# Splitting the top-8 router into four pieces spread over three feed-forward blocks

### What does this kernel compute?

```python
def _L0_ffn_ref(x, W1, W2, ln_g, ln_b, router_W, router_b, raw_U, raw_V, gamma):
    r_raw = _layernorm(x_flat, ln_g, ln_b) @ router_W.T + router_b     # 512 router columns
    r = jnp.clip(r_raw, -TAU, TAU)
    alpha = jax.nn.softplus(r)
    phi, idx = jax.lax.top_k(alpha, TOP_K)                             # TOP_K = 8
    S_sum = jnp.sum(phi, axis=-1, keepdims=True)
    Z = phi / (S_sum + EPS) * jnp.tanh(S_sum)
    h_lat = jnp.einsum('nd,nkd->nk', x_flat, U_sel)
    dyn = jnp.einsum('nk,nkd->nd', h_lat * Z, V_sel).reshape(B, S, D) * gamma
    static = (jax.nn.gelu(x_flat @ W1.T, approximate=False) @ W2.T).reshape(B, S, D)
    return static + dyn

x = x + ga * _L0_attn_ref(h, ...)
h = _layernorm(x, axis=-1) * (1 + cb) + sb
x = x + gb * _L0_ffn_ref(h, ...)       # x: (16, 2048, 1024), hidden size 4096
```

### Which lines change?

The generator gets one more `yield` in each router half, between the softplus and top-8 chain and the product with U. The four pieces are emitted as follows: the chain of half 0 after block 4; the rest of half 0 and the chain of half 1 after block 5; the rest of half 1 after block 6. Before, both halves stood after block 4. Both table loads are now emitted in both halves, two more per tile.

```diff
-            if hf == 0:
-                preload_tab(6)
+            preload_tab(6)
             s(lambda e: e.activation(tokA[:], stg32[:, 1, :], AF.Exp), ["stg32:1"], ["tokA"])
...
-            if hf == 1:
-                preload_tab(10)
+            preload_tab(10)
             v(lambda e: e.tensor_scalar(colb[:, 3:4], colb[:, 2:3], -1.0, 1.0, ALU.mult, ALU.add),
...
             v(lambda e: e.scalar_tensor_tensor(tokA[:], stg32[:, 1, :], phib[:, 7:8], stg32[:, 1, :],
                                                ALU.is_ge, ALU.mult),
               ["stg32:1", "phib"], ["tokA"])
+            yield
             for dc in range(8):
                 t_mm(aTOK[:, 0:NB], hffnt[:, par, dc, tsl], ut[:, dc, :],
...
-            pump(2)
+            pump({0: 2, 1: 2, 2: 2, 3: 2, 4: 1, 5: 2, 6: 1, 7: 0}[w])
```

### What does the profiler show before the change?

How to read it: one execution, slowest core, us unless ns; L and a number is a source line. 1 busy time by engine, 2 the same in 40 slices (tenths; PEclk the granted TensorE clock), 3 DMA queues, 4 the chain that set the end, 5 groups by cost and what they waited for, 6 DMA issues and landing times.

```text
span 2952.4 us, 39656 instructions; the slowest of 8 cores (2929.3 to 2952.4 us)
## 1 busy us (share of the span) xinstructions
PE 1949.7 (66%) x13023; PEld 1412.4 (48%) x13040; DVE 819.6 (28%) x2100; ACT 576.4 (20%) x934; POOL 184.6 (6%) x352
## 2 busy tenths in 40 slices
PE   7774413132777776777767676868686867777776
PEld 7773401020555454554545454646364645554555
DVE  0003021241424232323232424242323324242410
ACT  0000000221222222222221212122222222222211
POOL 0000002020000000000000000000000000000000
PEclk9999996565887788888878788889797978887888
DMA  4432762298222323222232322222232322323123
GB/s 118 116 112 63 52 57 35 43 137 118 82 78 76 88 68 90 69 86 72 83 75 79 72 76 75 83 68 87 65 94 69 90 72 87 86 79 86 58 79 93
DMA packets 138724, 237.23 MB, mean 80 GB/s; under 512 B 21886, under 2 KB 57854, under 8 KB 133916
## 3 DMA queue, kind: packets, MB, share of 16 engines
q1 hardware_dynamic: 100124, 169.03, 20.7%
q0 software_dynamic: 33792, 55.18, 10.4%
q10 hardware_dynamic: 4608, 10.49, 3.0%
HBM read 246.79 MB, written 25.17 MB: 92 GB/s over the span
## 4 chain that ended last, share of the span: by engine, by line
PE 47%; DMA 19%; DVE 17%; issue 6%; ACT 5%; DVEq 4%; POOL 1%; ACTq 1%; SPq 0%; POOLq 0%
PE pbig L300 34%; PE pout L300 11%; DMA w2tw<-w2bf_scr 7%; DVEq L77 3%; DMA xt<-xT 3%; DVE sqb L951 2%; DMA outT<-x3st 2%; DVE rhs L858 2%; DVE hffnt L959 2%; DMA sqb<-wext_scr 2%; DMA wext_scr<-wcolb 1%; DMA stg<-RWT 1%; DMA w2tw<-wmod 1%; DMA xtb<-xT 1%; ACT sqb L965 1%
## 5 line engine op out<-in xcount | busy, mean ns | idle before, releaser
L300 PE MATMUL pbig<-hffnt,w1t 128*128 128x256 bf16 x4096 | 580.0, 310 | 37.4 <-ACT gelut L1086 37.4
L300 PEld LDWEIGHTS pbig<-hffnt,w1t 128*128 128x128 bf16 x4096 | 445.6, 111 | 167.8 <-issue 68.4
L300 PE MATMUL pout<-gelut,w2tw 128*128 128x256 bf16 x4096 | 480.6, 276 | 41.8 <-DMA w2tw<-w2bf_scr 29.2
L300 PEld LDWEIGHTS pout<-gelut,w2tw 128*128 128x128 bf16 x4096 | 403.2, 99 | 103.3 <-issue 52.1
L1086 ACT ACTIVATE gelut<-pbig 128x256 bf16<-128x256 f32 x512 | 195.5, 385 | 1123.2 <-PE pbig L300 1122.3
L300 PE MATMUL pbig<-ut,hffnt 128*128 128x512 bf16 x256 | 114.3, 626 | 212.8 <-DVE tokA L1032 212.8
L1108 DVE SCALAR_TENSOR_TENSOR x3st<-pout,vecs,x2t 128x256 f32<-128x256 f32 x128 | 56.1, 479 | 520.8 <-PE pout L300 466.2
L312 ACT ACT_TABLE_LOAD x132 | 169.4, 1283 | 3.4 <-PEq L174 1.1
L300 PEld LDWEIGHTS pbig<-ut,hffnt 128*128 128x128 bf16 x256 | 33.0, 138 | 284.3 <-issue 284.3
L300 PE MATMUL pbig<-rhs,m_sb 128*128 128x256 bf16 x1024 | 135.0, 275 | 19.0 <-DVE x2t L911 19.0
L122 POOL DMA_DIRECT2D xtb<-xT x120 | 63.8, 531 | 1277.8 <-DVE sqb L951 847.4
(11 more groups left out here) (246 smaller groups left out, 1740.0 us busy)
## 6 DMA issues: line engine op xcount, KB each, us to landing
w2tw<-w2bf_scr SPq DMA_DIRECT2D x512, 256.0 KB, 2.7
xt<-xT SPq DMA_DIRECT2D x128, 128.0 KB, 2.5
outT<-x3st POOLq DMA_DIRECT2D x128, 128.0 KB, 2.6
w2tw<-wmod SPq DMA_DIRECT2D x8, 1024.0 KB, 6.1
w2tw<-wmod POOLq DMA_DIRECT2D x8, 1024.0 KB, 6.3
xt<-wmod ACTq DMA_DIRECT2D x8, 1024.0 KB, 6.3
w1t<-W1T POOLq DMA_DIRECT2D x8, 1024.0 KB, 34.3
w2bf_scr<-W2T POOLq DMA_DIRECT2D x32, 256.0 KB, 89.2
```

The source lines that it names most:

```text
L300: cx.op("tensor", lambda e: e.matmul(out_ap, lhs, rhs, start=start, stop=stop), reads=reads, writes=writes, pe_skip=True)
```

### What were the times without the change?

| | |
|---|---|
| Time before, median of 2 runs | 2957.49 us (2947.07 to 2967.9) |
| Profiled execution | 2953.49 us |
| Its span, slowest core (core 2) | 2952.4 us |
| PE busy | 1949.7 us (66%) |
| DVE busy | 819.6 us (28%) |
| ACT busy | 576.4 us (20%), of it 169.4 us in 132 table loads of 1283 ns |
| Mean granted TensorE clock, cores 0 to 7 | 0.828 to 0.834 |
| Mean of one Gelu, 128x256 | 385 ns |

### What did the forecast say?

The prediction took the kernel to be latency-bound, TensorE idle until the top-8 mask is ready. It counted 15.5 us less in each of 15 tiles, 232 us, took off 20 us, and gave 2745 us, range 2690 to 2830 us.

### Faster or slower?

The kernel now needs 3.5% less time.

The changed kernel takes 2852.16 us (median of 11 runs) against 2961.52 us for the kernel before (median of 10 runs). The ratio is 0.965, with a 95% interval of 0.9629 to 0.9671. The kernel is faster by about 109 us by these medians and by 103 us by the ratio, about half of the forecast 212 us. (The ratio leaves out executions in which a die ran disturbed, the medians do not.)

What follows compares the result with a forecast made beforehand.

Steps and rivals of the forecast that it cites:

- the Gelu wait: TensorE waiting before W2 for Gelus queued on ScalarE behind the chain: some 2.6 us, twice per tile.
- the wait for the mask: In each router half TensorE stands still until VectorE and ScalarE have the top-8 mask: 199.6 us in 30 waits.
- puts 32 W1 matmuls of 3.4 us under each chain: In blocks 5 and 6, 32 W1 matmuls taking 3.4 us run during each 6.5 us router chain.
- The Gelu's start: Behind the chain's last Exp and a 1.28 us table load: scores end at 1529.2, Gelus start at about 1534.8 us.
- one tile stood for fifteen: First scores to end of block 5's W1: 38.7 us becomes 23.2 us, 15.5 us less in each of 15 tiles.
- U products and handovers: Per tile after the change 2 x 4.7 us: 6.5 us less half of the 3.6 us of U matmuls.
- the 20 us held in reserve: Taken off the 232 us gain for halves that start or fall cold and W2 transfers that meet the router.
- the W2 transfers: Transfers for W2 that now meet the router, expected to cost part of the 20 us taken off.
- the clock gives back: In each U product, full clock returns half of the 3.6 us of U matmuls.
- The slow case of the forecast: Clock near 0.50 through blocks 5 and 6, 12 us per tile, U products slow: about 2930 us; within 2% had chance 0.05.

### Why was the prediction right in direction and wrong in size?

**The main cause.** The forecast was 2745 us, with a range of 2690 to 2830 us; measured was 2852.16 us, ratio 0.965. About half of the expected gain is taken back because the Gelus of blocks 5 and 6 stand on ScalarE behind the router's softplus and top-8 chain, and through the shared PSUM bank that stops TensorE after 16 of the block's 32 W1 matmuls. With the chain's Exp, Ln and table loads left out and plain copies on VectorE in their place, the kernel took 2695.73 us, 156 us less. With only the four chunks of these blocks put into four banks, it took 2782.98 us, 69 us less. The forecast had allowed for a part of the Gelu wait, 2.6 us twice per tile, but not for the stop within W1, which the 69 us price. The rest of the miss is a clock that falls more often than it assumed, and a tile that was not typical.

**Right: the wait for the mask disappears.** It was 212.8 us in the whole program and is 13.2 us, all in tile 0. That the cut inside each half does it, and not the distance between the halves, was shown by a kernel with uncut halves after blocks 4 and 5: it kept the 212.8 us and took 2934.52 us, ratio 0.9944. The U product also got its full clock back, as forecast: 114.3 us before, 63.8 us after, where 1.8 us for each of 30 halves makes 54 us.

**Wrong: "puts 32 W1 matmuls of 3.4 us under each chain", with TensorE then waiting some 2.6 us before W2.** This is the step that failed. The Gelu's start had been worked out well, 5.6 us after the end of the scores and behind one table load; the trace shows 5.7 us (1489.51 to 1495.24 us). But the forecast let TensorE finish W1 before it needed that Gelu. The code has two cells in a bank and orders by bank, so the third chunk already waits for the Gelu of the first. From the end of the scores to the start of W2 the forecast had 3.4 + 2.6 = 6.0 us. The trace has 1489.51 to 1499.13 us, 9.6 us: 1.9 us for 16 matmuls, 4.33 us of idle time, 3.4 us for the other 16. Half 1 has 9.5 us, and the mean of all 30 halves is 9.4 us. The excess of 3.4 us, 30 times, is 102 us: 52 us of it is wait (4.33 for 2.6 us), the rest the clock in the second 16 matmuls. With four banks the wait was 2.59 us, as forecast.

**Also wrong: one tile stood for fifteen.** The forecast took the gain in one tile, 38.7 us less 23.2 us from its first scores to the end of block 5's W1, times 15. By the start records that tile took 38.4 us, where the fifteen tiles of that core took 35.3 to 38.5 us, in the mean 36.2 us. These two rows of the kernel before, 35.3 us apart, are from another tile:

```profile
2101.01 1.67 PE L300 MATMUL pbig<-wg,hffnt 128*128 128x512 bf16 x7
...
2136.31 3.66 PE L300 MATMUL pout<-gelut,w2tw 128*128 128x256 bf16 x32
```

In most tiles either the second scores or block 5's W1 were not slow, or less so. That is 2.2 us in each of 15 tiles, 33 us of gain that was never there. All terms together, as means over the 15 tiles (of the slowest core):

| us per tile | forecast | measured |
|---|---|---|
| Stretch before the change | 38.7 | 36.5, with the 0.3 us by which the forecast's window starts earlier |
| After: scores of both halves | 5.2 | 5.6 |
| After: end of scores to start of W2, both halves | 12.0 | 18.8 |
| After: U products and handovers | 9.4 | 8.8 |
| After: W2 of blocks 5 and 6 | 7.0, at full speed | 8.2 |

The differences make 10.0 us per tile, and the shorter waits for W2 give about 1 us back (14.5 us over the program). Fifteen times 9.0 us is 135 us; less the 20 us held in reserve, it is 115 us, near the 118 us between the forecast gain of 212 us and the 94.2 us of the two profiled spans. That the 102 us of the one step come so close to the 107 us between 2745 and 2852.16 us is therefore partly luck: the untypical tile and the other clock losses stand against the reserve and the W2 transfers.

**Wrong in part: "the clock gives back".** The forecast took nearly all work from the first scores to the end of W1 at full speed, less 20 us in all for reserve. In one tile of the kernel after the clock falls during each of the two waits of 4.33 us, and once more in the handovers between them. Counted from start to start, the 16 matmuls after the waits take 3.4 and 3.2 us for 1.75 us, the W2 of block 5 takes 4.3 us for 3.5 us, and the scores of half 1 take 3.25 us for 1.8 us. That is 1.6 + 1.5 + 0.8 + 1.4 = 5.3 us in this tile, of which the first two are already within the 102 us above. The granted clock on the median core rose from 0.83 to 0.86, but TensorE's busy time was 1949.7 us before and 1947.2 us after: what the U product gained, W1 and W2 lost. The Trainium skill ("TensorE: Matmul & The Clock Gate", section "What's actually happening") states that the default state is the throttled one and that activity releases it. The trace agrees: 1.00 until 1493.9 us, within the wait, then 0.51 until 1500.5 us, and 0.97 from there on, while matmuls ran. The W1 and W2 part hangs on the Gelu wait: with the chain off ScalarE, W1 took 565.7 us in the whole program in place of 614.4 us, and W2 492.5 us in place of 501.2 us. The scores do not: in that kernel, without any Gelu wait before them, the scores of half 1 were slow in 9 of 15 tiles, against 7 of 15 in the changed kernel, and in a tile of it the clock fell in the handovers of 1.06 us and 0.52 us behind the U product. No run took the handovers out.

**The slow case of the forecast** had the Gelu waits and handovers hold the clock near 0.50 through blocks 5 and 6, with U products that stay slow, and a time of 2930 us. By its own terms, 12 us and 3.6 us per tile against a gain of 15.5 us, it comes to no gain at all, about 2960 us. It came true in part: the clock did fall in both blocks, and W1 and W2 took 55.0 us more in all, not 180 us, and the U products ran at full speed.

**Not counted: the W2 transfers.** The forecast took 20 us off for them and for halves that run cold all the same. They gained instead: TensorE's idle time before W2 fell from 29.2 to 14.7 us. The reading is that the router's time is now spread over more blocks, while the W2 of the blocks after them arrives; with uncut halves after blocks 4 and 5 it was 12.3 us. When the chain left ScalarE and the blocks became short again, 37.8 us of it appeared (31.4 us of it between 600 and 2640 us), which fits that reading. No run tested it.

**Not a cause: the table loads as such.** The two loads that the change adds per tile do not slow the kernel with uncut halves, which has all 164 of them and took 2934.52 us against 2954.03 us before. The load that stands between the chain and the Gelu is part of the 4.33 us: without both loads per half, and Square in place of Exp and Ln, the wait was 2.91 us and the time 2787.09 us.

**What stays open.** With four banks the kernel took 2782.98 us, still 38 us above the forecast. Its trace has 16.9 us of waits for W2, scores of half 1 that are slow in 11 of 15 tiles (3.0 to 3.6 us for 1.9 us), and a W2 of block 6 that takes 5.1 to 5.3 us for 3.66 us behind its Gelu wait in 13 of 15. So the bank moved part of the clock loss and did not remove it. Why the clock falls in the handovers of some tiles and not of others is open.

### What carries over to other kernels?

When independent work is put under a latency chain, check every engine that both use. Here TensorE was free, but the block's own Gelus stood in ScalarE's queue behind the chain, so the cover ended where the block first needed one of them. That point is set by the buffer that the late instruction still holds. With two chunks to a bank it is the third chunk, with four banks it is W2, and the difference was 69 us. A shorter wait is worth more than its own length where it keeps the clock up: without the table loads TensorE waited 40 us less and the kernel was 65 us faster. And before a stretch is multiplied by the number of tiles, it is read in all of them: here the tile that was read was 2.2 us longer than the mean of the fifteen, worth 33 us of forecast.

### What did the runs show of the hardware?

Behind the chain, the table load costs ScalarE 1.41 us, a little more than its own 1283 ns. With it, the Gelu began 1.61 us after the start of the chain's last Exp: the Exp ran from 1493.63 to 1493.92 us, the load from 1493.94 to 1495.22 us, and the Gelu started at 1495.24 us. Without it, and with Square in place of Exp, the Gelu began 0.20 us after that start, before the 0.29 us of the instruction ahead of it were over:

```profile
1473.90 0.29 ACT L1015 ACTIVATE colb<-colb,cvals 128x1 f32<-128x1 f32 x1 [1.12 <-DVE colb L1014]
1474.10 0.64 ACT L1083 ACTIVATE gelut<-pbig 128x256 bf16<-128x256 f32 x2
```

TensorE's wait shrank by the same 1.42 us. The Trainium skill ("ScalarE: Activation LUTs", section "What ACT_TABLE_LOAD costs") gives 1283 ns for the load too, but adds a drain of about 1380 ns to every switch; in this trace no such time stands between them, and the measured cost decides.

The granted clock did not come down with the same idle time each time. After 2.9 us of waiting, 16 matmuls took 3.45 us in one half and 1.91 us in the other half of the same tile; over the tiles of that kernel they were slow in all 15 first halves and at the full clock in 8 of 15 second halves.
